# A limit-based choice of 64 tokens on half rows, and the second layer's first one-hots and tables moved into the next attention

## The edit

The row of 1024 scores of a sequence becomes two rows of 512, so that VectorE works on four partitions. Each half row gives its 64 largest values in order. From the two ordered lists comes the 64th largest of the sequence, a limit; each token's score is compared with it, and TensorE counts, with the matrices that the routing's ranks use, how many such tokens stand ahead of it. The positions then lie by token already. The eight passes are spread over the rounds by EIGHTS. The one-hots, the tables and the weights of the routing of layer 1, group 0 leave that routing, which ends after 12 steps instead of 17, and stand in the token choice of group 1. STEPS changes with them: (0, 1) ends before step 10 of the routing, and (1, 0) begins at round7 and places 35 steps instead of 38. The first weights of (1, 0) are loaded after the home rows of (0, 1).

```diff
+EIGHTS = ((2, 4, 5, 6, 7, 8, 8, 8), (0, 0, 0, 2, 4, 6, 7, 8))
+def routing_steps(l, g):
+    return 12 if (l, g) == (1, 0) else ROUTING_STEPS[l]
     (0, 1): {
-        ..., "round1": 1, "round7": 2, "gates0": 1, "gates1": 1,
-        "0max": 1, "0pv": 1, "1max": 1, "1pT": 2, "1pv": 1, "sel": 1, "sel_max": 3, "routing0": 1, "routing1": 1, "routing2": 1,
-        "routing3": 2, "routing4": 3, "routing5": 1, "routing7": 1, "routing9": 1, "routing10": 1, "routing11": 4, "routing13": 2,
+        ..., "round1": 1, "round4": 1, "round7": 1, "gates1": 1, "0exp": 1, "1exp": 1,
+        "0max": 1, "0pv": 1, "1max": 1, "1pT": 2, "1pv": 2, "sel": 2, "sel_max": 3, "routing0": 1, "routing1": 1, "routing2": 1,
+        "routing3": 2, "routing4": 3, "routing5": 1, "routing7": 1, "routing8": 1, "routing9": 2,
     (1, 0): {
-        "round1": 1, "round2": 1, "round3": 1, "round4": 1, "round5": 2, "gates0": 1, "gates1": 1, "0max": 1, "0pT": 1, "0pv": 1,
+        "round7": 2, "gates0": 1, "gates1": 1, "0max": 1, "sel": 1, "0pT": 1, "0pv": 1,
 ...
 # sync: in layer1_attention
                 results(0, g)
+                if g == 1:
+                    first_weights(1, 0)
 ...
 # tensor: in layer1_attention
-                for i in range(TILES_PER_BATCH):
-                    mm = nc.tensor.transpose(PS[0:GB, 2 + i // 4, ...], of_token[:, i::TILES_PER_BATCH, 3], ident)
+                for i in range(BANK // P):
+                    mm = nc.tensor.transpose(PS[0:2 * GB, 2, i * P:(i + 1) * P], of_token[:, i::BANK // P, 3], ident)
 ...
+                    if r == ROUNDS - 1 and g == 0:
+                        order(g)
+                    elif r == 3 and g == 1:
+                        pe.wait_ge(gate_done, tiles_before(1, 0))
+                        for choice in range(2):
+                            tables(1, 0, choice, 4)
                     tiles(f"round{r}")
+                    if r == (ROUNDS - 3, ROUNDS - 1)[g]:
+                        pe.wait_ge(limit_ready, g + 1)
+                        pe.wait_ge(proj_done, PIECES * g + 8 + (2, 6)[g])
+                        nc.tensor.transpose(bank(1, 0, GB), limit_row[:], ident[0:GB, 0:GB]).then_inc(limit_T_ready, 1)
-                tiles("gates0", "gates1")
+                tiles("gates0")
+                if g == 1:
+                    order(g)
+                tiles("gates1", "pos")
                 pe.wait_ge(proj_done, PIECES * (g + 1))
-                pe.wait_ge(pos_ready, g + 1)
-                for i in range(TILES_PER_BATCH):
-                    mm = nc.tensor.transpose(bank(3, GB * i, GB * (i + 1)), sel_pos[:, i * P:(i + 1) * P], ident[0:GB, 0:GB])
-                mm.then_inc(posT_ready, 1)
-                tiles("pos")
                 branches(g, tiles)
 ...
 # vector: choose_tokens (eight: max and match_replace on 4 x 512; merge: 8 small operations
 # that give the limit; compared: 2; placed: 12 small operations)
+                if g == 1:
+                    for k in range(2):
+                        for half in range(2):
+                            onehots(1, k, half)
                 dve.wait_ge(sel_sc_done, g + 1)
+                k = 0
                 for r in range(ROUNDS):
-                    of = sel_s if r == 0 else sel_rest
-                    then(vec.max(top8[:], of[:]))
-                    then(vec.match_replace(sel_rest[:], top8[:], of[:], LOWEST))
+                    while k < EIGHTS[g][r]:
+                        eight(k)
+                        k += 1
+                    if r == 3 and g == 1:
+                        tables(1, 0, 4)
+                        weights1(0)
+                    elif r == (ROUNDS - 3, ROUNDS - 1)[g]:
+                        merge()
+                    elif r == ROUNDS - 1 and g == 0:
+                        placed()
                     tiles(f"round{r}")
-                then(vec.tensor_tensor(sel_rest[:], sel_s[:], sel_rest[:], ALU.not_equal))
-                then(vec.tensor_tensor_scan(sel_pos[:], sel_rest[:], sel_rest[:], 0.0, ALU.add, ALU.max))
+                    if r == (ROUNDS - 3, ROUNDS - 1)[g]:
+                        compared()
                 tiles("gates0")
-                then(vec.scalar_tensor_tensor(sel_pos[:], sel_pos[:], con("first_place")[0:GB, :], sel_rest[:], ALU.add, ALU.mult))
-                vec.tensor_scalar(sel_pos[:], sel_pos[:], -1.0, None, ALU.add).then_inc(pos_ready, 1)
+                if g == 1:
+                    placed()
```

More of the change, by code:

```diff
@@ L135, in constants @@
         "full_tiles": rows(P * np.arange(GT)),
-        "first_place": TOPK * p[:, None],
+        "batch_place": rows(1 + TOPK * np.repeat(np.arange(GB), TILES_PER_BATCH)),
+        "batch_start": rows(np.tile(np.arange(TILES_PER_BATCH) > 0, 2 * GB)),
         "choice_tile": rows(np.arange(2 * GT)),
@@ L376, in two_layers @@
         comp_p = carve([P, CT, COMP])
-        sel_s, sel_rest = (attention_mem[0:GB, scores_at + j * SEQ:scores_at + (j + 1) * SEQ] for j in range(2))
-        assert scores_at + 2 * SEQ <= carved[0]
-        sel_pos = sel_s
+        sel_s = attention_mem[0:2 * GB, scores_at:scores_at + BANK]
+        sorted_at = scores_at + BANK
+        best, best_up, best_T, up_T = (attention_mem[0:32, sorted_at + j * TOPK:sorted_at + (j + 1) * TOPK] for j in range(4))
+        floor, floor_T = (attention_mem[0:32, sorted_at + 4 * TOPK + j * 32:sorted_at + 4 * TOPK + (j + 1) * 32] for j in range(2))
+        assert sorted_at + 4 * TOPK + 64 <= carved[0] and TOPK == 64
         sel_one = con_sb[:, C_AT["cos"][0]:C_AT["cos"][0] + GT * P].rearrange("p (b i r) -> p b i r", b=GB, r=P)
@@ L386, in two_layers @@
         comp_max, comp_sum, comp_f = (sb(n, [P, CT]) for n in ("comp_max", "comp_sum", "comp_f"))
-        top8 = sb("top8", [GB, 8])
+        larger = sb("larger", [32, 2, GB])
+        limit_row = sb("limit_row", [GB, P])
+        above = sb("above", [P, 2, GB, TILES_PER_BATCH], BF16)
+        in_tiles, in_batch, in_order = (sb(n, [P, 2, GB, TILES_PER_BATCH]) for n in ("in_tiles", "in_batch", "in_order"))
+        wanted = sb("wanted", [P, GB])
+        within, no_more, chosen = (sb(n, [P, GB, TILES_PER_BATCH]) for n in ("within", "no_more", "chosen"))
         of_token = sb("of_token", [P, GT, 4])
@@ L424, in two_layers @@
             sem(n) for n in ("branch_scores", "branch_max", "branch_exp", "branch_pT", "branch_pT_done", "branch_pv", "branch_added"))
-        pos_ready, posT_ready, one_ready, win_summed = (sem(n) for n in ("pos_ready", "posT_ready", "one_ready", "win_summed"))
+        limit_ready, limit_T_ready, above_ready, order_ready, order_read, one_ready, win_summed = (
+            sem(n) for n in ("limit_ready", "limit_T_ready", "above_ready", "order_ready", "order_read", "one_ready", "win_summed"))
         sel_ready, sel_done, sel_max_ready, sel_normed, sel_added = (
@@ L605, in _ @@
                     layer1_attention(g, tiles)
-                for k in range(ROUTING_STEPS[attention]):
+                for k in range(routing_steps(attention, g)):
                     if attention == 1 and g == 1 and k == 7:
@@ L611, in _ @@
                 tiles.next(max(0, EXPERT_TILES - W_BUFS + 1 - tiles.s))
-                first_weights(*divmod(GROUPS * l + beside + 1, GROUPS))
+                if (l, beside) != (0, 1):
+                    first_weights(*divmod(GROUPS * l + beside + 1, GROUPS))
             for s in range(-1, EXPERT_TILES):
@@ L728, in layer1_attention @@
                 deviation(0, GT // 2, GT, LN_EPS)
-                if g == 1:
-                    first_tiles(1, 0)
                 tiles("ln1")
@@ L737, in layer1_attention @@
                 for bb in range(GB):
-                    tiles(*ATTENTION1[half * bb:half * (bb + 1)])
-                    biased(g, bb)
+                    tiles(*ATTENTION1[half * bb:half * (bb + 1) - bb])
+                    if bb == 0:
+                        biased(g, 0)
+                if g == 1:
+                    first_tiles(1, 0)
+                tiles(ATTENTION1[ROUNDS - 1])
+                biased(g, 1)
                 rest = ATTENTION1[ROUNDS:]
@@ L1032, in bank_free @@
                         pe.wait_ge(proj_done, PIECES * g + 8 * bb + j - 3)
+                    if bb and j == 5 and g == 0:
+                        pe.wait_ge(above_ready, g + 1)
                 def piece(bb, j):
@@ L1071, in scores @@
                         pe.wait_ge(bs_added, n)
+                    else:
+                        pe.wait_ge(order_read, g + 1)
                     for i in range(TILES_PER_BATCH):
@@ L1152, in branches, with order @@
                 tiles("1pv")
+            def order(g):
+                pe.wait_ge(above_ready, g + 1)
+                pe.wait_ge(proj_done, PIECES * g + 8 + 6)
+                n, of = 2 * GB * TILES_PER_BATCH, above[:].rearrange("p k b i -> p (k b i)")
+                nc.tensor.matmul(bank(1, 0, n), before_b[:], of, start=True, stop=True)
```

(67 more changed lines are left out.)

## The program it belongs to

```python
def _L1_attn_ref(hidden_states, ...):
    B, L, H = hidden_states.shape
    gates = jax.nn.sigmoid(hidden_states @ Wg + bg)
    ...
    k_eff = min(SELECT_K, L)                       # 64
    scores = (hidden_states @ Ws + bs)[..., 0]
    _, idx = jax.lax.top_k(scores, k_eff)
    idx = jnp.sort(idx, axis=-1)
    selected = jnp.take_along_axis(hidden_states, idx[..., None], axis=1)
    sel_out = _adjust(_attend(selected, Wq, bq, Wk, bk, Wv, bv), L)
    ...

x = x + _L0_attn_ref(_layernorm(x, axis=-1), ...)
x = x + _L0_ffn_ref(_layernorm(x, axis=-1), ...)   # 8 experts, top 2, and a shared one
x = x + _L1_attn_ref(_layernorm(x, axis=-1), ...)
x = x + _L1_ffn_ref(_layernorm(x, axis=-1), ...)   # 8 experts, top 2
```

## Baseline

| what | value |
|---|---|
| time, median of 3 runs | 932.39 us |
| profiled execution, its time | 928.47 us |
| profiled execution, its span | 926.5 us |
| TensorE matmul busy | 776.2 us (84% of the span) |
| VectorE busy | 528.1 us (57%) |
| ScalarE busy | 339.6 us (37%) |
| GpSimd busy | 406.6 us (44%) |
| chain that ended last | PE 60%, DVE 16%, DMA 7%, POOL 6%, ACT 5%, issue 4% |
| mean granted clock of TensorE | 0.950 |

### Its profile

How to read it: one execution, slowest core, us unless ns; L and a number is a source line. 1 busy time by engine, 2 the same in 40 slices (tenths; PEclk the granted TensorE clock), 3 DMA queues, 4 the chain that set the end, 5 groups by cost and what they waited for, 6 DMA issues and landing times.

```text
span 926.5 us, 17564 instructions
## 1 busy us (share of the span) xinstructions
PE 776.2 (84%) x5680; PEld 681.2 (74%) x5681; DVE 528.1 (57%) x1520; ACT 339.6 (37%) x757; POOL 406.6 (44%) x407
## 2 busy tenths in 40 slices
PE   4999977998999799688788977288899899899990
PEld 2675745786888799586687867277898898799990
DVE  4556757744555644264944656876556656744443
ACT  2333523462344433234534443245364442112221
POOL 2102120014425465365525673247247656566752
PEclk9999999999999999998989999599899999999995
DMA  8000011002223555842213446414245665987755
GB/s 300 1 1 1 1 46 38 27 15 81 86 65 117 173 160 141 257 121 70 77 49 114 123 119 177 122 38 140 61 133 178 191 203 180 290 267 228 241 158 142
DMA packets 89820, 114.19 MB, mean 123 GB/s; under 512 B 10896, under 2 KB 64016, under 8 KB 89360
## 3 DMA queue, kind: packets, MB, share of 16 engines
q1 hardware_dynamic: 79760, 92.75, 33.1%
q0 software_dynamic: 9984, 20.47, 8.0%
HBM read 96.66 MB, written 16.52 MB: 122 GB/s over the span
## 4 chain that ended last, share of the span: by engine, by line
PE 60%; DVE 16%; DMA 7%; POOL 6%; ACT 5%; issue 4%; SPq 1%; DVEq 0%; ACTq 0%; POOLq 0%
PE PS L801 18%; PE PS L793 8%; PE PS L919 5%; PE PS L895 5%; PE PS L908 3%; PE PS L866 3%; PE PS L932 3%; POOL home L660 2%; PE PS L967 2%; POOL tile_x L642 2%; POOL rstd L673 2%; DMA tile_x<-rows,token_at 2%; DMA normedT<-home 2%; DMA home<-tile_y,home_at 2%; PE PS L786 1%
## 5 line engine op out<-in xcount | busy, mean ns | idle before, releaser
L801 PE MATMUL PS<-tile_xT,weights_mem 128*128 128x128 f32 x2184 | 290.5, 279 | 24.4 <-ACT tile_xT L1205 11.0
L801 PEld LDWEIGHTS PS<-tile_xT,weights_mem 128*128 128x128 f32 x2184 | 271.0, 194 | 33.9 <-issue 18.3
L660 POOL DMA_INDIRECT home<-tile_y,home_at x156 | 157.4, 1009 | 240.5 <-ACT tile_y L1205 190.5
L642 POOL DMA_INDIRECT tile_x<-rows,token_at x156 | 156.3, 1002 | 121.0 <-DVE home_at L1634 55.1
L793 PE MATMUL PS<-expert_mem,hidT 128*128 x1092 | 151.6, 279 | 2.7 <-ACT tile_y L1205 1.3
L1457 DVE TENSOR_TENSOR hidT<-act_g,PS 128x512 f32<-128x512 f32 (+1 forms) x140 | 87.2, 623 | 108.2 <-PE PS L801 79.2
L793 PEld LDWEIGHTS PS<-expert_mem,hidT 128*128 128x128 f32 x1092 | 135.8, 193 | 6.5 <-issue 5.5
L1216 ACT ACTIVATE act_g<-PS 128x512 f32<-128x512 f32 (+1 forms) x140 | 76.8, 549 | 170.6 <-PE PS L801 169.2
L1205 ACT ACTIVATE tile_y<-PS 128x128 f32<-128x128 f32 x117 | 32.5, 278 | 113.2 <-PE PS L793 111.4
L1205 ACT ACTIVATE attention_mem<-PS 128x512 f32<-128x512 f32 (+4 forms) x62 | 38.0, 622 | 88.0 <-PE PS L908 48.5
L919 PEld LDWEIGHTS PS<-attention_mem 128*128 128x128 f32 x512 | 61.8, 196 | 7.3 <-issue 5.4
(11 more groups left out here) (245 smaller groups left out, 1076.7 us busy)
## 6 DMA issues: line engine op xcount, KB each, us to landing
weights_mem<-in_wg SPq DMA_DIRECT2D x78, 256.0 KB
weights_mem<-in_wu SPq DMA_DIRECT2D x78, 256.0 KB
weights_mem<-in_wg SPq DMA_DIRECT2D x78, 176.0 KB
weights_mem<-in_wu SPq DMA_DIRECT2D x78, 176.0 KB
rows<-routed SPq DMA_DIRECT2D x4, 1024.0 KB, 5.9
normedT<-home SPq DMA_DIRECT2D x16, 256.0 KB, 4.0
routed<-home SPq DMA_DIRECT2D x16, 256.0 KB, 5.2
tile_x<-rows,token_at POOLq DMA_INDIRECT x156
```

The source lines that it names most:

```text
L642: pool.indirect_dma_start(tile_x[:, t % X_BUFS, :], None, rows[l][g], bass.IndirectOffsetOnAxis(ap=token_at[:, n % 2, t:t + 1], axis=0)).t ...
L660: pool.indirect_dma_start(home[l][g], bass.IndirectOffsetOnAxis(ap=home_at[:, n % 2, t:t + 1], axis=0), tile_y[:, t % Y_BUFS, :], None).th ...
L801: mm = nc.tensor.matmul(bank(tile_banks(alone, c % 2)[m], j * P, (j + 1) * P), weights_mem[:, c % W_BUFS, m, j * P:(j + 1) * P], tile_xT[: ...
```

## A guess before measuring

Stages were bound differently: VectorE's passes in group 0's choice, then TensorE's 28 us; group 1 already by TensorE. Gains 5 + 8 - 5 - 2 = 6 us, perhaps 2 more, from 932.4 gave about 924 us, range 908 to 937.

## Timing with the edit

New time over old: 0.9725, so faster.

The changed kernel takes 907.28 us (904.72 to 908.05, 6 runs) against 932.74 us before (927.64 to 938.17, 6 runs): 25.5 us less, a ratio of 0.9725, 95% interval 0.969 to 0.976. The profiled execution took 907.29 us with a span of 905.5 us. Of the 19 runs of the kernel before that stand beside the last two experiments, three were slow (over 1.5% above the fastest) and are left out of their ratios and of their median.

A forecast was written before the change was run, and what follows sets the result against it.

The forecast's parts named there:

- half of their 10 us or so fits into its idle time, so 5 us come back: Group 0's branches: five added tile steps of about 10 us, half hidden in TensorE's idle time, cost 5 us.
- Choice of group 0: 5 us forecast: Token choice of group 0: wide passes fall from 19.3 to about 10 us, TensorE's 28 us then decide, gaining about 5 us.
- The end of group 0's routing: 8 us forecast: End of group 0's routing: five tile steps run before step 10, scatter and load start under ranks and places, 8 us gained.
- 2 more for the loads: End of group 0's routing: the home load, no longer behind the first weights, may add 2 us of gain.
- 6 us gained and 8 lost by the forecast: Group 1: the lighter stage shortens by some 6 us, three tile steps returned to the end cost 8 us: 2 us lost.
- the strongest way to a slower kernel: Group 1: VectorE's longer queue idles TensorE until the limit is found, the stage does not shorten, returned tiles cost fully: 942 us.

The follow-up runs named there:

- the last two experiments: The kernel before with the choice on half rows, one-hots' order as before: 923.26 us; the changed kernel with that order undone: 921.87 us.

## Review

### Why the prediction was wrong

The forecast was 924 us, range 908 to 937; the kernel took 907.28 us. The direction was right, the size a third of the measured one.

**The main cause was not in the sum.** By the timed runs more than half of the 25.5 us comes from the order of two operations of VectorE, the one-hots (2.5 us together) by which TensorE gathers the 64 chosen tokens. Before, they stood behind the maxima of the branches; the diff puts them ahead. With that order alone undone, the changed kernel takes 921.87 us instead of 907.28 (ratios to the kernel before 0.9921, interval 0.9893 to 0.9949, and 0.9725, interval 0.969 to 0.976); with that order alone put into the kernel before, it takes 916.46 us instead of 931.28. In the traces of both pairs 11.7 us of this lie in the branches of the two groups. The diff moves `chosen_onehots()` from behind `maxima(0)` to the start of `gates`, in lines that its print leaves out, and the prediction gave the move no term. In the kernel before VectorE had the data at 465.34 us, waited idle for 4.01 us for the branches' scores, worked through the maxima, and began the one-hots at 472.47 us, while TensorE waited 3.70 us for them, and 3.00 us in group 1. Behind the wait the 32 gathering products took 5.46 us where they take 3.74 us without it. The Trainium skill, "Perfetto Trace Analysis", section "Tensor Engine Instruction", says that VectorE takes its instructions strictly first in, first out; the rows agree, since an operation whose input lay ready stood behind one that was waiting.

**The step that failed: "half of their 10 us or so fits into its idle time, so 5 us come back".** The change moves five steps of the expert tiles from the end of group 0's routing to earlier places; they were to lengthen the branches of group 0 by 5 us. Four of them landed there, and the branches became 2.7 us shorter (51.56 to 48.85 us), because the wait for the one-hots went at the same time. With the order undone and the tiles as changed the branches take 56.20 us, 4.6 us more than before: by itself the term was about right. What the step had wrong is that it left the stage's waiting as it was: it was read from TensorE's busy share of the stage, 47.95 of 57 us, and not from what the engine waited for in the idle 9 us, of which the same diff takes 3.7 us away.

**Choice of group 0: 5 us forecast, 8.1 measured** (41.75 to 33.61 us). That TensorE would decide was right: with 32.00 of 33.61 us it is busy nearly throughout. The term counted on its idle time alone, which fell from 5.4 to 1.6 us. Its busy time fell too, from 36.36 to 32.00 us, with 200 products for 214 and a granted clock of 1.00 for 0.92; where TensorE waited 3.1 us for the positions before, it waits 1.3 us for the limit. The eight passes over the scores fell from 19.3 to 10.0 us, as estimated. With the choice on half rows alone, and the order as before, the kernel took 923.26 us, 7 us less than its runs of before.

**The end of group 0's routing: 8 us forecast and 2 more for the loads; 12.0 measured** (from the routing's last result, the places, to the first sum of home rows -14.1, the routing ahead +2.1), of which the sums and the normalisation give 1.5 back. The reason given, tiles that end early, was a part of it; the routing's one-hots on VectorE and, as far as one trace tells, the order of the loads were others:

- Early tiles alone, on the kernel before, gave no gain (936.17 us, ratio 1.004). The first sum came 11.2 us behind the places for 15.4, held by home rows whose load was issued behind eight loads of weights, and VectorE made the routing's one-hots until 1.68 us ahead of it. Branches and routing took 7.2 us more.
- With the tiles put back late in the changed kernel (921.73 us) VectorE waited 8.27 us for the home rows, and the sum came 13.0 us behind the places.
- With the routing's one-hots, tables and weights put back in the changed kernel (914.38 us) VectorE worked on them until the sum, 10.3 us behind the places.
- With early tiles, the one-hots moved away and the home load ahead of the weights, as in the changed kernel, the sum came 1.3 us behind the places.

The 2 us for the loads were reasoned from a home load that stands behind the weights; in the kernel before these weights were issued by 578.6 us, ahead of the last scatter's landing at 582.36, and only with the early tiles do they come in its way. What the new order of the loads is worth by itself was not tried. How much time all these moves make beyond the choice is not settled by the timed runs: 915.12 us with the choice alone, its new order of one-hots included, against 907.28, with intervals that overlap (the two traces differ by 9.5 us), and 923.26 against 921.87 where the order is as before.

**Group 1: 6 us gained and 8 lost by the forecast.** The choice of group 1 became 4.9 us shorter, and all that follows the first half of its branches 8.2 us longer, near both terms. Against the second trace of the kernel before they are 7.7 and 4.9 us, so whether group 1 lost or gained by these two is not settled. What the prediction named as the strongest way to a slower kernel, TensorE waiting in group 1 until the limit is found, was there too, but only for 3.67 us. The 2.7 us that the first half of its branches gained belong to the order again: with the order undone it took 26.10 us for 21.71.

**The rows were of one execution.** The profiled span of before was 926.5 us, and a second trace of the same kernel has 932.7 us. The stages of the first trace account for 21.0 of the 25.5 us.

### What to carry to other kernels

Where an engine on the path waits for a small operation, look when the input of that operation was ready, and what its engine did in between: an operation put behind another that waits is late for no reason, and moving it ahead cost nothing here that the stages show. Read a diff for every operation that changes its place, also where the place looks like tidying. Where a stage starts at the latest of several conditions, one of them moved alone shows little (4.2 us of 14.1 here); look which of them now comes last, also in the order in which loads are issued, before giving it up.

### What the runs showed of the hardware

- Most of the waits of TensorE for the chosen tokens' one-hots cost more than their length. Behind waits of 3.7 us (kernel before) and 5.2 us (changed kernel with the order undone) the next 32 products ran for 5.46 and 5.63 us, at a mean granted clock of 0.69 and 0.66, where they take 3.74 us at 1.00 without the wait. The two levels of the clock are 1.2 and 2.4 GHz. It did not always come so: in group 1 of the changed kernel with the order undone, behind a wait of 3.48 us, they took 3.84 us at 1.00. Nor does this wait alone tell the clock of the branches: with the choice alone, where the wait is gone, their mean was 0.93, the products at 1.00 and the fall later in the stage.
- The clock also differed where the waits hardly did: in the routing of group 0 TensorE waited 6.8 us for gathered tiles in the changed kernel with the order undone and 7.1 us in the changed kernel itself, at clocks of 0.84 and 0.98. Why it fell there was not tried.
- A maximum-of-eight over 4 x 512 took 680 ns and over 2 x 1024 1214 ns, a replacement 662 and 1196 ns: here the time goes with the length of the row, and doubling the partitions cost nothing that these rows show.
